# Latent attention branch: row sums by matmuls with ones, division moved behind the product, remote gate taken from PSUM

## The edit

The latent probabilities are transposed without having been normalised. Job m computes two sets of four products into the two halves of its bank: the probabilities with the latent values, and the probabilities with `head_v`, whose fill becomes 1.0 instead of 1/8 (the 1/8 moves into the instruction that makes the latent values), so that the second half holds each row's sum for each of its heads, repeated over the head's 16 columns. VectorE takes the reciprocal of that half (128x256) and multiplies the first half by it, into the input of job r; the ScalarE copy that stood there goes. The remote part is gated once for each group, by one VectorE instruction of 128x512 that reads job r's bank, in the place of a ScalarE copy of the bank and of two VectorE instructions of 128x256. The VectorE sums and their reciprocal and the two GpSimd multiplications go. A wait is added ahead of the latent mask, for the exponentials two tiles earlier.

```diff
@@ -1030,7 +1030,7 @@
             nc.gpsimd.affine_select(part, part, pattern=[[-2, LP], [1, CH], [0, DH1]], compare_op=ALU.not_equal,
-                                    fill=1.0 / POOLED, base=-half, channel_multiplier=0).then_inc(step, 1)
+                                    fill=1.0, base=-half, channel_multiplier=0).then_inc(step, 1)
             done += 1
@@ -1134,8 +1134,7 @@
         lmax = sb("latent_max", [P, TILES, CH])
-        lsum = sb("latent_sum", [P, TILES, CH])
-        linv = sb("latent_inv", [P, TILES, CH])
+        linv = sb("latent_inv", [P, GT])
         with ExitStack() as early:
@@ -1146,7 +1145,7 @@
         PT = [sb(f"probsT{k}", [P, QUAD, 2 * W]) for k in range(2)]
-        gated = [sb(f"gated{i}", [P, DC, P]) for i in range(3)]
+        gated = [sb(f"gated{i}", [P, DC, P]) for i in range(2)]
         AO = [sb("att_h", [P, DC, P], FP32R), sb("att_l", [P, DC, P], FP32R)]
@@ -1178,14 +1177,12 @@
         lPT_out = sem("lPT_out")
-        rT_out, r2_out = sem("rT_out"), sem("r2_out")
+        inverted_latent, rT_out, r2_out = sem("inverted_latent"), sem("rT_out"), sem("r2_out")
         EVACUATED = {"x": (pooled, 2), "l": (gkv_out, 1), "q": (q_out, 1), "k": (k_out, 1), "v": (v_out, 1),
...
         lexpd = sem("lexpd")
-        lsummed, linverted = sem("lsummed"), sem("linverted")
-        lnormed = sem("lnormed")
         v_shift = [sem(f"v_shift{half}{parity}") for half in range(2) for parity in range(2)]
@@ -1275,11 +1272,6 @@
 
-                def latent_norm(at, t):
-                    pool.wait_ge(linverted, at.after(1, 1))
-                    nc.gpsimd.tensor_tensor(lE[t][:], lE[t][:], linv[:, t, :].unsqueeze(2).to_broadcast([P, CH, LAT]),
-                                            ALU.mult).then_inc(lnormed, 1)
-
 
@@ -1297,8 +1289,6 @@
                 spread(FIRST, 1)
-                for t in range(TILES):
-                    latent_norm(FIRST, t)
                 for k in range(2):
@@ -1306,8 +1296,7 @@
                      group(spread, 1, 0), only(LAST.n, inputs.quantise, pool, At(0))],
-                    [block(norm, 1, 0), tile(root, -3), group(latent_norm, 1, 0), group(latent_norm, 1, 1),
-                     block(norm, 1, 1), group(spread, 1, 1), only(LAST.n, inputs.over_scale, pool, At(2)),
+                    [block(norm, 1, 0), tile(root, -3), block(norm, 1, 1), group(spread, 1, 1), only(LAST.n, inputs.over_scale, pool, At(2)),
                      only(LAST.n, inputs.quantise, pool, At(1)), only(LAST.n, inputs.over_scale, pool, At(3))],
@@ -1350,10 +1339,6 @@
                         nc.scalar.copy(lPT[:, :, n * P:(n + 1) * P], b[:].rearrange("p (u q) -> p u q", u=LP)).then_inc(lPT_out, 1)
-                    if kind == "m":
-                        nc.scalar.copy(RT[:], b[:, 0:GT]).then_inc(rT_out, 1)
-                    if kind == "r":
-                        nc.scalar.copy(R2[at.g][:], chunked(b)).then_inc(r2_out, 1)
 
@@ -1364,7 +1349,7 @@
                     wait_earlier(act, projected, at.after(2, t))
-                    nc.scalar.copy(AO[0][:], gated[2][:]).then_inc(ah_out, 1)
+                    nc.scalar.copy(AO[0][:], gated[1][:]).then_inc(ah_out, 1)
 
@@ -1385,7 +1370,6 @@
                     exps(FIRST, 1, k)
-                    fill(FIRST, *FIRST_ORDER[11 + k])
 
@@ -1409,8 +1393,8 @@
                     [group(fill, 1, "t", 1), block(exps, 1, 0), block(probs_out, -1, 0), block(probs_out, -1, 1),
-                     group(fill, 1, "m", 0), only(LAST.n, inputs.steps, act, At(EARLY_NEXT[0])), tile(attention_high, -2),
-                     block(exps, 1, 1), group(fill, 1, "r", 0), weight_jobs(False)],
+                     only(LAST.n, inputs.steps, act, At(EARLY_NEXT[0])), tile(attention_high, -2),
+                     block(exps, 1, 1), weight_jobs(False)],
                 ])
@@ -1462,8 +1446,9 @@
                     dve.wait_ge(gq_out, at.after(1, 1))
-                    nc.vector.tensor_tensor(GV[:], fill_bank(at, "l", 0)[:, GT + LAT:GT + LAT + P].unsqueeze(1).to_broadcast([P, LP, P]),
-                                            head_v[:].rearrange("p l h d -> p l (h d)"), ALU.mult).then_inc(gkv_out, 1)
+                    nc.vector.scalar_tensor_tensor(GV[:], fill_bank(at, "l", 0)[:, GT + LAT:GT + LAT + P].unsqueeze(1).to_broadcast([P, LP, P]),
+                                                   1.0 / POOLED, head_v[:].rearrange("p l h d -> p l (h d)"),
+                                                   ALU.mult, ALU.mult).then_inc(gkv_out, 1)
 
@@ -1483,6 +1468,7 @@
                     dve.wait_ge(filled["s"], at.after(2, t + 1))
+                    wait_earlier(dve, lexpd, at.after(2, t - 1))
                     mask = lat_masks[:, at.g * TILES + t, :].unsqueeze(1).to_broadcast([P, CH, LAT])
@@ -1491,16 +1477,15 @@
 
-                def latent_sum(at, t):
-                    dve.wait_ge(lexpd, at.after(2, t + 1))
-                    nc.vector.tensor_reduce(lsum[:, t, :], lE[t][:], AX.X, ALU.add).then_inc(lsummed, 1)
+                def latent_divide(at):
+                    dve.wait_ge(filled["m"], at.after(1, 1))
+                    b = fill_bank(at, "m", 0)
+                    nc.vector.reciprocal(linv[:], b[:, GT:2 * GT]).then_inc(inverted_latent, 1)
+                    dve.wait_ge(inverted_latent, at.after(1, 1))
+                    nc.vector.tensor_tensor(RT[:], b[:, 0:GT], linv[:], ALU.mult).then_inc(rT_out, 1)
 
...
                     ffn.low(dve, weight_job(at, m), fill_bank(at, "w", m))
-
-                def latent_inverse(at):
-                    dve.wait_ge(lsummed, at.after(2, 2))
-                    nc.vector.reciprocal(linv[:], lsum[:]).then_inc(linverted, 1)
 
@@ -1509,19 +1494,20 @@
 
-                def gate_remote(at, t):
-                    cols = slice(t * P, (t + 1) * P)
+                def gate_remote(at):
+                    dve.wait_ge(filled["r"], at.after(1, 1))
+                    dve.wait_ge(gate_out, at.after(2, 2))
+                    nc.vector.scalar_tensor_tensor(R2[at.g][:], TG[at.g][1][:], 1.0, chunked(fill_bank(at, "r", 0)),
+                                                   ALU.add, ALU.mult).then_inc(r2_out, 1)
+
+                def gated_sum(at, t):
                     dve.wait_ge(r2_out, at.after(1, 1))
-                    nc.vector.scalar_tensor_tensor(gated[1][:], TG[at.g][1][:, :, cols], 1.0, R2[at.g][:, :, cols],
-                                                   ALU.add, ALU.mult).then_inc(lgated, 1)
-
-                def gated_sum(at, t):
-                    dve.wait_ge(lgated, at.after(4, 2 * t + 2))
-                    nc.vector.tensor_tensor(gated[2][:], gated[0][:], gated[1][:], ALU.add).then_inc(summed, 1)
+                    dve.wait_ge(lgated, at.after(2, t + 1))
+                    nc.vector.tensor_tensor(gated[1][:], gated[0][:], R2[at.g][:, :, t * P:(t + 1) * P], ALU.add).then_inc(summed, 1)
 
...
                     dve.wait_ge(ah_out, at.after(2, t + 1))
-                    nc.vector.tensor_tensor(AO[1][:], gated[2][:], AO[0][:].bitcast(FP32), ALU.subtract).then_inc(al_out, 1)
+                    nc.vector.tensor_tensor(AO[1][:], gated[1][:], AO[0][:].bitcast(FP32), ALU.subtract).then_inc(al_out, 1)
 
@@ -1574,9 +1560,6 @@
                 values(FIRST)
-                for t in range(TILES):
-                    latent_sum(FIRST, t)
-                latent_inverse(FIRST)
                 for k in range(2):
@@ -1585,6 +1568,10 @@
 
+                latent_divide(FIRST)
+
+                gate_remote(FIRST)
+
                 def weight_lows(last):
@@ -1616,21 +1603,19 @@
                     [block(inverse, 1, 0), tile(gate_local, -2),
-                     tile(gate_remote, -2), tile(gated_sum, -2), group(latent_mask, 1, 0), group(latent_max, 1, 0),
+                     tile(gated_sum, -2), group(latent_mask, 1, 0), group(latent_max, 1, 0),
                      group(latent_mask, 1, 1), group(latent_max, 1, 1), block(mask_scores, 2, 0),
...
                     [group(keys, 1), block(inverse, 1, 0), tile(residual, -3),
-                     tile(statistics, -3), group(latent_sum, 1, 0), tile(aggregate, -3),
-                     tile(variance, -3), group(latent_sum, 1, 1), group(latent_inverse, 1), block(inverse, 1, 1),
+                     tile(statistics, -3), tile(aggregate, -3),
+                     tile(variance, -3), block(inverse, 1, 1),
                      group(values, 1), block(mask_scores, 2, 0), block(maximum, 2, 0), block(mask_scores, 2, 1),
                      input_scales(), tile(normalise, -3), block(maximum, 2, 1), weight_lows(True)],
-                    [tile(gate_local, -2), tile(gate_remote, -2),
-                     tile(gated_sum, -2), tile(attention_low, -2), block(inverse, 1, 0), block(mask_scores, 2, 0),
+                    [tile(gate_local, -2), tile(gated_sum, -2), tile(attention_low, -2), group(latent_divide, 1), block(inverse, 1, 0), block(mask_scores, 2, 0),
```

(10 more changed lines are left out.)

## What the kernel has to compute

```python
Q, K, V = x @ wq, x @ wk, x @ wv                   # 16 heads of 16
local = _local_window_attn(Q, K, V)                # window of 64
GQ = x @ wgq                                       # 8 latent heads of 16
GK = _pool_to_latents(x @ wgk)                     # means over 8 rows: 64 latents
GV = _pool_to_latents(x @ wgv)
lsc = jnp.einsum('bhsd,bhnd->bhsn', GQ, GK) / np.sqrt(LAT_HD)
lsc = jnp.where(lmask[None, None], lsc, -jnp.inf)
lp = jax.nn.softmax(lsc, axis=-1)
rem = jnp.einsum('bhsn,bhnd->bhsd', lp, GV)
rem = rem.transpose(0, 2, 1, 3).reshape(Bx, Sx, LATENT_DIM) @ r_out_w
gl = jax.nn.sigmoid(jnp.einsum('bhsd,hd->bhs', Q, gate_local_w))[..., None]
gr = jax.nn.sigmoid(jnp.einsum('bhsd,hd->bhs', Q, gate_remote_w))[..., None]
out = (gl * local + gr * rem) ... @ w_out
```

## The kernel as it stood

| | us |
|---|---|
| median of 3 runs (lowest to highest) | 442.47 (439.74 to 442.71) |
| profiled execution, its own time | 441.09 |
| its span on the slowest core | 439.1 (cores: 432.3 to 439.1) |
| busy over the span: PE / PEld | 364.0 / 319.9 |
| busy over the span: VectorE (DVE) | 332.4 |
| busy over the span: ScalarE (ACT) | 262.6 |
| busy over the span: GpSimd (POOL) | 194.4 |

### Its profile

The page is one execution under the profiler, slowest core; times in us unless marked ns, Lnnn a source line. Parts: engine busy times, 40 slices in busy tenths (PEclk is TensorE's granted clock), DMA queues, the critical chain, the costliest instruction groups (busy, mean ns, idle before and its releaser), DMA issues. The chain is left out here.

```text
span 439.1 us, 9478 instructions; the slowest of 8 cores (432.3 to 439.1 us)
## 1 busy us (share of the span) xinstructions
PE 364.0 (83%) x3580; PEld 319.9 (73%) x3580; DVE 332.4 (76%) x684; ACT 262.6 (60%) x808; POOL 194.4 (44%) x227
## 2 busy tenths in 40 slices
PE   3796999899979999737697799798878577799984
PEld 3685998899979988636576477686766456699963
DVE  1486579687875797775974867987987986999692
ACT  2844755895449557762167688678668763343532
POOL 7206013334222444655453474383474452556542
PEclk9999999999989999976889799999999799989999
DMA  6985000300130322000010001010000000000001
GB/s 164 310 232 163 2 1 1 73 2 1 23 75 1 99 71 49 1 1 1 0 43 6 1 1 39 1 38 13 2 21 20 1 2 0 1 1 13 24 13 48
DMA packets 12620, 17.18 MB, mean 39 GB/s; under 512 B 1568, under 2 KB 9760, under 8 KB 12192
## 3 DMA queue, kind: packets, MB, share of 16 engines
q1 hardware_dynamic: 12576, 16.59, 14.1%
HBM read 10.03 MB, written 1.05 MB: 25 GB/s over the span
## 5 line engine op out<-in xcount | busy, mean ns | idle before, releaser
L388 POOL TENSOR_TENSOR a_probs<-a_probs,a_inv 128x512 f32<-128x512 f32 x32 | 33.2, 1040 | 106.2 <-DVE a_inv L538 106.2
L434 ACT ACTIVATE a_probs<-a_scores,a_negmax 128x128 f32<-128x128 f32 x128 | 50.0, 397 | 8.5 <-DVE a_negmax L534 8.3
L1324 ACT ACTIVATE c_probs<-c_scores,c_negmax 128x128 f32<-128x128 f32 x128 | 49.9, 394 | 1.4 <-DVE c_negmax L1435 1.4
L1259 POOL TENSOR_TENSOR c_probs<-c_probs,c_inv 128x512 f32<-128x512 f32 x32 | 33.3, 1046 | 31.2 <-DVE c_inv L1439 31.2
L699 PE MATMUL a_score<-a_kT,a_q 128*128 128x128 f32 x256 | 31.9, 276 | 0.0
L699 PEld LDWEIGHTS a_score<-a_kT,a_q 128*128 128x128 f32 x256 | 30.5, 191 | 0.8
L487 ACT COPY a_probsT<-a_trans 128x512 f32<-128x512 f32 x32 | 17.1, 587 | 18.3 <-PE a_trans L719 18.2
L2238 PE MATMUL d_down<-d_w,d_hT 128*128 128x256 f32 x96 | 22.3, 382 | 2.9 <-ACT d_hT L2252 1.8
L1430 DVE TENSOR_TENSOR c_scores<-c_score,masks 128x512 f32<-128x512 f32 x32 | 21.6, 674 | 4.2 <-PE c_score L1737 4.2
L434 ACT ACTIVATION_READ_ACCUMULATOR a_probs<-a_scores,a_negmax 128x1 f32 x128 | 24.7, 193 | 0.0
L53 PE MATMUL a_fill<-a_xT_h,a_wq_h 128*128 128x256 f32 x64 | 20.9, 327 | 4.4 <-DVE a_wq_l L558 3.0
(11 more groups left out here) (299 smaller groups left out, 1296.1 us busy)
## 6 DMA issues: line engine op xcount, KB each, us to landing
a_v_shifted<-a_v SPq DMA_DIRECT2D x6, 512.0 KB, 6.2
a_staged<-L_attn_w_qkv SPq DMA_DIRECT2D x5, 512.0 KB, 11.5
c_v_shifted<-c_v SPq DMA_DIRECT2D x12, 128.0 KB, 2.3
x<-L_attn_x SPq DMA_DIRECT2D x4, 256.0 KB, 10.0
a_staged_o<-L_attn_w_out SPq DMA_DIRECT2D x2, 512.0 KB, 13.1
out<-x SPq DMA_DIRECT2D x8, 128.0 KB, 1.7
d_rows<-L_ffn_w_down SPq DMA_DIRECT2D x1, 704.0 KB, 11.2
d_rows<-L_ffn_w_gate SPq DMA_DIRECT2D x1, 640.0 KB, 6.1
```

What stands on the lines that cost most here:

```text
L388: nc.gpsimd.tensor_tensor(e[:], e[:], inv[:, j % 2, k, :].unsqueeze(2).to_broadcast([P, QUAD, 2 * W]), ALU.mult).then_inc(normed, 1)
L434: last = nc.scalar.activation(E[j % 2][k][:, u, :], Sm[k][:, u, :], ACT.Exp, bias=negmax[:, k, u:u + 1], accum_out=sums[:, j % 2, k, u:u + 1])
L1259: nc.gpsimd.tensor_tensor(e[:], e[:], inv[:, j, k, :].unsqueeze(2).to_broadcast([P, QUAD, 2 * W]), ALU.mult).then_inc(normed, 1)
L1324: last = nc.scalar.activation(E[j][k][:, u, :], Sm[k][:, u, :], ACT.Exp, bias=negmax[:, k, u:u + 1], accum_out=sums[:, j, k, u:u + 1])
```

## Expected

No engine saturated, VectorE nearest (27.58 of 32 us); the in-order sequence on VectorE and TensorE counts. 3.7 us plus three times 1.5, less 0.8, about 7, shaded to 6: 448.5 us, range 440 to 455.

## Timing with the edit

Slower: a run takes 3.0% more time than it did.

The changed kernel took 456.32 us (median of four runs) against 441.77 us: a ratio of 1.030, with a 95% interval of 1.024 to 1.037, so 3% slower. One of the four runs was disturbed (483.13 us) and is left out of the ratio; the five undisturbed ones in all, two of them taken beside it, lie between 451.27 and 456.84 us with a median of 455.1 us. The execution in the trace is the 451.27 us one, with a span of 449.6 us (median of its eight cores 445.5 us; before 436.0 us).

What follows compares the result with a forecast made beforehand.

Steps and rivals of the forecast that it cites:

- this chain: First group: remote projection waits for 1.97 us more products, 1.75 us reciprocal and the multiply, less a copy; next transposes queue behind.
- the reciprocal of 128x256: On VectorE, once per group: 6.25 ns a column from two smaller shapes, estimated at 1.75 us for 256 columns.
- added products: On TensorE, a second set of products as long as the first: 1.97 us a group.
- the projection of the first group: Remote projection on TensorE in the first group: about 3.7 us later, with the next group's transposes queued behind.
- the give-back: Three later groups: of 2.5 to 3 us lost, 1 to 1.5 us return one block earlier, where sums and normalisation vanish.
- 0.8 us back at the tail: At the tail of the kernel: 0.8 us is subtracted from the predicted loss.
- Lowering the sum: Final step of the forecast: the summed loss of about 7 us was shaded to 6.
- the distance of the slowest core: Gap between the slowest core and the others; the prediction gives no term for it.
- The strongest case against the forecast: Three groups: removals release the window's normalisation 2 us earlier, products fill idle TensorE time; 437 us; faster by over 1%: 0.13.

## Afterwards

### Why the prediction had the direction right and the size wrong

The main cause, shown: for each group the change put 1.9 us of new products on TensorE and 1.76 us of reciprocal on VectorE between the latent product and the remote projection, behind which TensorE holds its next work, and both showed in the time. With both left out the kernel took 439.2 us, level with the kernel before (440.5 us, the median of its runs beside these). With the products alone it took 446.6 us, with the reciprocal alone 450.5, with both, as changed, 455.1. (Without the reciprocal a VectorE copy hands the product on undivided; without the products the reciprocal is taken of the latent product itself.) Measured from the kernel with neither, the products cost 7.4 us and last 7.6 us in all, the reciprocal cost 11.3 us and lasts 7.0 us in all, and both together cost 15.9 us. The reciprocal costs by its place on this path and not as work of VectorE: one of the same size that nothing waits for, put a block earlier into the kernel without the division's reciprocal, added nothing (443.8 us with it, 446.6 without). For the products no such run exists, so whether they cost because the division waits for them or as work of TensorE wherever they stand is not shown.

TensorE waited 0.6 us in all for the remote projection's input before the change and 6.5 us after it. This wait alone does not measure the loss: it was 0.6 us with the products alone, 9.6 us with the reciprocal alone and 2.4 us with neither. The Trainium skill, "PSUM — Partial Sum Buffer", section "Engine vs sequencer instructions", says that matmuls start and complete in program order and that VectorE's queue is strictly first in, first out; the traces agree, since nothing behind the waiting projection started ahead of it.

The prediction named this chain and sized its parts well. It estimated the reciprocal of 128x256 at 1.75 us from two smaller shapes; it took 1758 ns. It estimated 1.97 us of added products a group; they took 1.89 us. It estimated that the projection of the first group would start 3.7 us later; from the start of the product it came 3.57 us later (6.09 against 2.52 us).

Two steps failed. The first is the give-back. The prediction let each of the three later groups lose 2.5 to 3 us in its fourth block and get 1 to 1.5 us back one block earlier, where the sums and the normalisation vanish. The loss was 2.3 to 2.6 us, and the lag changed by no more than 0.2 us over the blocks between (the lag is the start of a block's first window mask against the kernel before, on the median core). With the products and the reciprocal both left out, so that the removals act with the new gate and a VectorE copy alone, the lag stood at -1.1 us after the first group and at -1.2 us in the last group's second block: nothing was gained in the three later groups. The freed time turned into another wait. The block where the sums were, in a timeline: the first product of TensorE's job v (the value projection), VectorE's inverse of the window's sums right behind the place of the latent sums, TensorE's next window scores and VectorE's first mask on them (start, us, engine; idle before in brackets), in the kernel before,

```profile
290.13 0.39 PE L53 MATMUL c_fill<-c_w_h,c_xT_h 128*128 128x256 f32 x1 [0.36 <-DVE c_kT L1471]
...
292.61 0.12 DVE L1439 RECIPROCAL c_inv<-c_sums 128x4 f32<-128x4 f32 x1
...
293.20 1.10 PE L1737 MATMUL c_score<-c_kT,c_q 64*64 64x128 f32 x32
...
294.34 0.69 DVE L1430 TENSOR_TENSOR c_scores<-c_score,masks 128x512 f32<-128x512 f32 x1 [0.97 <-PE c_score L1737]
```

and in the kernel after:

```profile
296.54 0.39 PE L53 MATMUL c_fill<-c_w_h,c_xT_h 128*128 128x256 f32 x1
...
298.91 0.18 DVE L1423 RECIPROCAL c_inv<-c_sums 128x4 f32<-128x4 f32 x1 [1.03 <-ACT c_probs L1313]
...
299.61 1.10 PE L1725 MATMUL c_score<-c_kT,c_q 64*64 64x128 f32 x32
...
300.75 0.69 DVE L1414 TENSOR_TENSOR c_scores<-c_score,masks 128x512 f32<-128x512 f32 x1 [1.01 <-PE c_score L1725]
```

Before, VectorE came to the window's inverse without idling; after, it waits 1.03 us for ScalarE's exponentials, and then as before about a microsecond for TensorE's scores. From its job v to these scores TensorE took 3.07 us in both, waiting for no other engine in between. The block's end hung on TensorE's own work, which the removals do not touch, and not on VectorE.

The sum, in the traces: the prediction had 3.7 us in the first group, three times 1.5 us, and 0.8 us back at the tail, about 7 us, and then lowered it to 6. The median core in the traces shows 3.3 us after the first group, three times about 2.4 us net, and 0.9 us back: 9.6 us. The give-back that did not come is 2.7 us of the difference. Lowering the sum had no row behind it.

The second failed step is a term that the prediction put at nothing: the distance of the slowest core, which is the metric, from the others. The measured loss is 14.6 us (455.1 against 440.5), 5 us more than the sum in the traces. In five runs of the changed kernel the slowest core stood 4.1 to 9.5 us above the median core, 6.1 us in the middle one; in eighteen of the kernel before, 0.9 to 5.2 us, 2.4 in the middle. The median core itself took 446.8 us over these runs against 435.5, so the traced execution, with 445.5, is at the low end. In the changed kernel the slow cores are by and large those with a lower granted TensorE clock: in the run of 456.84 us the slowest core took 455.1 us at a clock of 0.946, the fastest 443.0 us at 0.968. Without the new products the distance was 1.4 to 3.9 us, with the median core at 446.0 us: what the products cost beside the reciprocal lies nearly all between the cores. Why they spread the cores is not shown: only the 451.27 us execution of the changed kernel has a trace, and its spread is small (4.1 us).

The strongest case against the forecast, that the removed sums and multiplications release the window's own work, fell: without the added products and reciprocal the kernel is level with before. The gate taken once per group from PSUM does not cost anything either: with the gate put back, each tile gated from a ScalarE copy as before, the kernel took 454.8 us. Nor did the one other order that was tried bring anything back: with the scores ahead of the product, the projection behind the window's products and the division behind the window's masks it took 454.3 us, the wait reappearing ahead of the projection.

### What to carry to other kernels

Before moving arithmetic, ask which queue waits for its result and what stands behind that wait: 1.75 us of VectorE work cost nothing in a block where VectorE would have idled for another engine, and 2 to 3 us a group on a path from TensorE to VectorE and back. Work taken off engines that wait anyway, here two sums and two GpSimd multiplications a group, should be entered at zero until a row shows what their engine would do next. The reciprocal of the row sums had 16 columns, that of the repeated sums behind the product 256: count a division's elements, not its instructions.

### What the runs showed of the hardware

VectorE's reciprocal took 166 ns for 4 columns, 428 ns for 44, 753 ns for 96 and 1758 ns for 256, where a multiply of the same 128x256 shape from PSUM took 424 ns: near 6.3 ns a column. The Trainium skill, "VectorE: DVE Perf Modes", section "First, the fixed hardware budget", says that the reciprocal iterates its divide step, with a repeat count of 8; the trace agrees in that the reciprocal of 256 columns took 1758 ns where the multiply took 424 ns; the count of 8 itself no run here shows.

TensorE's granted clock fell behind some of the waits for the division. In the changed kernel the first group's projection started at 240.30 us after an idle of 2.40 us, and took 1.81 us where it took 1.10 before. Stretches on either side of that wait (length, busy us of PE, PEld, DVE, ACT, POOL, then the granted clock):

```profile
236.00:240.00 4.00, 1.90 (x9) 1.33 (x7) 2.03 (x2) 1.13 (x6) 0.00 (x0) 1.00 0.00 0
240.00:244.00 4.00, 3.70 (x32) 2.97 (x35) 1.31 (x4) 0.98 (x2) 1.00 (x1) 0.57 0.00 0
```

Stretches of the kernel without the second products, in a fourth block (the same columns); the projection started at 306.42 us after an idle of 2.38 us:

```profile
302.00:306.00 4.00, 2.04 (x37) 1.41 (x35) 3.15 (x6) 3.24 (x14) 0.00 (x0) 1.00 0.00 0
306.00:310.00 4.00, 3.58 (x43) 3.04 (x44) 3.54 (x8) 0.00 (x0) 2.08 (x2) 0.67 0.00 0
310.00:314.00 4.00, 3.37 (x38) 2.96 (x40) 1.51 (x3) 2.50 (x10) 0.00 (x0) 0.90 0.00 0
```

Part of the stretch from 306 us ran at the lower level, 1.2 GHz: there the 32 products of the window took 1.08 us, where they take 0.65 us at full clock. From 236 to 372 us of the traced executions, the median core stood at the lower level for 13.6 us before, 10.2 us after, 17.1 us without the second products and 20.4 us in the other order. So a kernel with 7.6 us less of TensorE work had TensorE at the lower clock for 6.9 us longer than the changed one; its other runs agree, with a mean granted clock of 0.948 to 0.953 on the median core against 0.953 to 0.962. That fits its giving back 4.6 us only, but no run separates the clock from the wait.
